# Splitting the hash attention and the tower's hidden features into smaller steps, placed at other points of the program order

### What does this kernel compute?

```python
byte_emb = emb_byte[chars]
hidx = _rolling_hashes(chars)                      # four hashes per byte: windows of 2, 4, 8, 16
scale_embeds = jnp.stack([hash_tables[s][hidx[:, :, s]] for s in range(4)], axis=2)
q = byte_emb @ Wq + bq
scores = jnp.einsum('bte,btse->bts', q, scale_embeds) / jnp.sqrt(jnp.float32(E))
w = jax.nn.softmax(scores, axis=-1)
hash_feat = jnp.einsum('bts,btse->bte', w, scale_embeds)
hash_feat = jax.nn.silu(causal_conv(hash_feat, conv_w) + conv_b)      # depthwise, 4 taps
feat = jnp.concatenate([byte_emb, hash_feat, mf], axis=-1)
h = jax.nn.silu(feat @ Win + b_in)
gates = jax.nn.sigmoid(h @ Wg + bg); drive = (1.0 - gates) * (h @ Wi + bi)
states = gated_scan(gates, drive)                  # along the sequence, in chunks of 32
h = _layer_norm(h + states @ Wo + bo, ln_g, ln_b)
for l in range(3):
    h = h + jax.nn.silu(h @ mlp_w[l] + mlp_b[l])
return h @ Wout + bout
```

### Which lines change?

The gather of a quarter starts as soon as the first hash length has its indices: each length has a PSUM bank and a semaphore count of its own, and the gathers of the first quarter run by length. `windows` is cut in two (up to the exponential, and behind it), `hidden` in three (transposes, convolution, projection). For sequence 0 the parts follow one another as before; for sequence 1 they are laid between the steps `tail` and `setup` of sequence 0, and `tail` of sequence 1 now begins behind all of `setup` of sequence 0. The buffer `la` of the layer norm no longer shares memory with `prod`. The arithmetic is the same.

```diff
 PROLOGUE = (
-    ("windows", 0, 0), ("hidden", 0, 0), ("windows", 0, 1), ("hidden", 0, 1), ("tail", 0, 0), ("tail", 0, 1),
-    ("tail", 0, 2), ("windows", 1, 0), ("tail", 0, 3), ("tail", 0, 4), ("tail", 0, 5), ("hidden", 1, 0), ("tail", 0, 6),
-    ("tail", 0, 7), ("windows", 1, 1), ("tail", 0, 8), ("hidden", 1, 1), ("setup", 0, 0), ("setup", 0, 1),
-    ("tail", 1, 0), ("setup", 0, 2), ("setup", 0, 3), ("tail", 1, 1), ("setup", 0, 4), ("tail", 1, 2), ("setup", 0, 5),
-    ("setup", 0, 6), ("tail", 1, 3), ("tail", 1, 4), ("tail", 1, 5), ("tail", 1, 6))
+    *(step for c in range(NC) for step in (
+        ("windows", 0, c, 0), ("windows", 0, c, 1), ("hidden", 0, c, 0), ("hidden", 0, c, 1), ("hidden", 0, c, 2))),
+    ("tail", 0, 0), ("tail", 0, 1), ("tail", 0, 2), ("windows", 1, 0, 0), ("tail", 0, 3), ("windows", 1, 0, 1),
+    ("tail", 0, 4), ("tail", 0, 5), ("hidden", 1, 0, 0), ("tail", 0, 6), ("hidden", 1, 0, 1), ("tail", 0, 7),
+    ("hidden", 1, 0, 2), ("tail", 0, 8), ("setup", 0, 0), ("setup", 0, 1), ("windows", 1, 1, 0), ("setup", 0, 2),
+    ("windows", 1, 1, 1), ("setup", 0, 3), ("hidden", 1, 1, 0), ("setup", 0, 4), ("hidden", 1, 1, 1), ("setup", 0, 5),
+    ("hidden", 1, 1, 2), ("setup", 0, 6), ("tail", 1, 0), ("tail", 1, 1), ("tail", 1, 2), ("tail", 1, 3), ("tail", 1, 4),
+    ("tail", 1, 5), ("tail", 1, 6))
...
-        la, lb = (prodf[:, i * NT * E:(i + 1) * NT * E].rearrange("p (n e) -> p n e", e=E) for i in range(2))
+        la = sb("la", [P, NT, E])[:]
+        lb = prodf[:, 0:NT * E].rearrange("p (n e) -> p n e", e=E)
...
-            pool.wait_ge(sem("idx"), 1)
-            for n in range(B * NT):
+            for i in range(B * NC):
                 for k in range(NW):
-                    pool.indirect_dma_start(emb[:, n, k, :], None, a["table"],
...
+                    if not i:
+                        pool.wait_ge(sem("idx"), k + 1)
+                    for n in range(i * TC, (i + 1) * TC):
+                        pool.indirect_dma_start(emb[:, n, k, :], None, a["table"],
...
             for k in range(NW):
-                o = bank[1][:, k * B * NT:(k + 1) * B * NT].rearrange("p (b n) -> p b n", b=B)
+                o = bank[4 + k][:, 0:B * NT].rearrange("p (b n) -> p b n", b=B)
                 mm(o, band[:, 0, k, :], xcol[:, :, 1:NT + 1], start=True, stop=False)
-                last = mm(o, band[:, 1, k, :], xcol[:, :, 0:NT], start=False, stop=True)
-            last.then_inc(sem("pe_hash"), 1)
+                mm(o, band[:, 1, k, :], xcol[:, :, 0:NT], start=False, stop=True).then_inc(sem("pe_hash"), 1)
...
-            dve.wait_ge(sem("pe_hash"), 1)
-            link(v.tensor_copy(hi32[:].rearrange("p k n -> p (k n)"), bank[1][:, 0:NW * B * NT]))
             for k in range(NW):
-                last = v.tensor_scalar(idx[:, k, :], hi32[:, k, :], MOD - 1, k * MOD, ALU.bitwise_and, ALU.bitwise_or)
-            last.then_inc(sem("idx"), 1)
+                dve.wait_ge(sem("pe_hash"), k + 1)
+                link(v.tensor_copy(hi32[:, k, :], bank[4 + k][:, 0:B * NT]))
+                v.tensor_scalar(idx[:, k, :], hi32[:, k, :], MOD - 1, k * MOD, ALU.bitwise_and, ALU.bitwise_or
+                                ).then_inc(sem("idx"), 1)
...
```

More of the change, by code:

```diff
@@ L419, in _ @@
             after(nc.gpsimd.memset(lnT[E:P, :], 0.0), "lnT_zero", 1)
-            pool.wait_ge(sem("idx"), 1)
-            for n in range(B * NT):
+            for i in range(B * NC):
                 for k in range(NW):
-                    pool.indirect_dma_start(emb[:, n, k, :], None, a["table"],
-                                            bass.IndirectOffsetOnAxis(ap=idx[:, k, n:n + 1].bitcast(U32), axis=0)
-                                            ).then_inc(sem(f"gathered{n // TC}"), 16)
+                    if not i:
+                        pool.wait_ge(sem("idx"), k + 1)
+                    for n in range(i * TC, (i + 1) * TC):
+                        pool.indirect_dma_start(emb[:, n, k, :], None, a["table"],
+                                                bass.IndirectOffsetOnAxis(ap=idx[:, k, n:n + 1].bitcast(U32), axis=0)
+                                                ).then_inc(sem(f"gathered{i}"), 16)
             n_corners = 0
@@ L447, in _, with windows, hidden @@
             act.wait_ge(sem("ld_w"), 16 * 4)
-            def windows(b, c):
-                i = b * NC + c
[L452 to L470, removed]
+            def windows(b, c, k):
+                if k == 0:
+                    i = b * NC + c
+                    act.wait_ge(sem("sc_shift"), i + 1)
+                    af(sc[:].rearrange("p n k -> p (n k)"), sc[:].rearrange("p n k -> p (n k)"), ACT.Exp, "sc_exp",
+                       scale=E ** -0.5)
+            def hidden(b, c, k):
+                i = b * NC + c
+                if k == 0:
+                    act.wait_ge(sem("pe_hfT"), i + 1)
+                    if i == 0:
+                        act.wait_ge(sem("pool_set"), 3)
+                    for half in range(2):
+                        at = KC - 1 - half + c * CT
+                        af(hfT[E * half:E * half + E, b, at:at + CT], bank[1][0:E, :], ACT.Copy, "hfT")
+                elif k == 1:
+                    act.wait_ge(sem("pe_conv"), i + 1)
+                    if i:
+                        act.wait_ge(sem("pe_h0"), i)
+                    af(cf[:], bank[1][0:E, :], ACT.Silu, "cf", bias=col("conv_b", 0, E))
+                else:
+                    act.wait_ge(sem("pe_h0"), i + 1)
+                    af(hT[:, i * CT:(i + 1) * CT], bank[3], ACT.Silu, "h0", bias=col("b_in"))
             def tail(b, k):
@@ L701, in _, with windows @@
             dve.sem_inc(sem("fcols"), 1)
-            def windows(b, c):
+            def windows(b, c, k):
                 i = b * NC + c
                 es = emb[:, i * TC:(i + 1) * TC]
[L707 to L714, removed]
-                over = sm[:].rearrange("p (n o) -> p n o", o=1).to_broadcast([P, TC, NW])
[L716 to L725, removed]
@@ new lines, in windows @@
+                over = sm[:].rearrange("p (n o) -> p n o", o=1).to_broadcast([P, TC, NW])
+                if k == 0:
+                    dve.wait_ge(sem("pe_q"), i + 1)
+                    if i:
+                        dve.wait_ge(sem("hf"), i)
+                    dve.wait_ge(sem(f"gathered{i}"), 16 * NW * TC)
+                    link(v.tensor_tensor(prod[:], es, bank[i % 2 * 2][:, 0:TC * E].rearrange("p (n o e) -> p n o e", n=TC, o=1)
+                                         .to_broadcast([P, TC, NW, E]), ALU.mult))
+                    link(v.tensor_reduce(sc[:], prod[:], AX.X, ALU.add))
+                    link(v.tensor_reduce(sm[:], sc[:], AX.X, ALU.max))
+                    v.tensor_tensor(sc[:], sc[:], over, ALU.subtract).then_inc(sem("sc_shift"), 1)
+                else:
+                    dve.wait_ge(sem("sc_exp"), i + 1)
+                    link(v.tensor_reduce(sm[:], sc[:], AX.X, ALU.add))
+                    link(v.reciprocal(sm[:], sm[:]))
+                    link(v.tensor_tensor(sc[:], sc[:], over, ALU.mult))
+                    link(v.tensor_tensor(prod[:], es, sc[:].rearrange("p n (k o) -> p n k o", o=1)
+                                         .to_broadcast([P, TC, NW, E]), ALU.mult))
+                    if i:
+                        dve.wait_ge(sem("pe_hfT"), i)
+                    v.tensor_reduce(hf[:], prod[:].rearrange("p n k e -> p n e k"), AX.X, ALU.add).then_inc(sem("hf"), 1)
@@ L1011, in _, with windows @@
             pe.wait_ge(sem("onehot"), 2)
-            def windows(b, c):
+            def windows(b, c, k):
                 i = b * NC + c
+                if k:
+                    return
                 for q in ((0, 1) if i == 0 else (i + 1,) if i + 1 < B * NC else ()):
@@ L1022, in windows, with hidden @@
                     last.then_inc(sem("pe_q"), 1)
-            def hidden(b, c):
+            def hidden(b, c, k):
                 i = b * NC + c
[L1027 to L1040, removed]
+                if k == 0:
+                    if i:
+                        pe.wait_ge(sem("h0"), i)
+                    mm(bank[3], gtab[:], onehot[:, i * CT:(i + 1) * CT], start=True, stop=False)
+                    pe.wait_ge(sem("hf"), i + 1)
+                    for n in range(TC):
+                        last = tr_(bank[1][0:E, n * P:(n + 1) * P], hf[:, n, :])
+                    last.then_inc(sem("pe_hfT"), 1)
+                elif k == 1:
+                    pe.wait_ge(sem("hfT"), 2 * (i + 1))
+                    for j in range(KC // 2):
+                        last = mm(bank[1][0:E, :], cdiag[:, j, :], hfT[:, b, c * CT + 2 * j:c * CT + 2 * j + CT],
+                                  start=(j == 0), stop=(j == KC // 2 - 1))
+                    last.then_inc(sem("pe_conv"), 1)
+                else:
+                    pe.wait_ge(sem("cf"), i + 1)
+                    mm(bank[3], c64("winh"), cf[:], start=False, stop=True).then_inc(sem("pe_h0"), 1)
```

### Where does the old version spend its time?

How to read it: one execution, slowest core, us unless ns; L and a number is a source line. 1 busy time by engine, 2 the same in 40 slices (tenths; PEclk the granted TensorE clock), 3 DMA queues, 4 the chain that set the end, 5 groups by cost and what they waited for, 6 DMA issues and landing times.

```text
span 436.2 us, 4949 instructions
## 1 busy us (share of the span) xinstructions
PE 320.9 (74%) x1739; PEld 163.0 (37%) x1741; DVE 233.6 (54%) x686; ACT 177.3 (41%) x288; POOL 79.0 (18%) x87
## 2 busy tenths in 40 slices
PE   3141837618568946497699999999878969995996
PEld 3030313513215732272134334334433432663564
DVE  1686053891728764879946866966821320254121
ACT  0001423005333433044265574675576554443452
POOL 6877777750000010100120000000000000000000
PEclk9999997668956678588559999999999986899799
DMA  5611111100000599609974000000000000000000
GB/s 138 139 25 28 24 27 29 24 18 0 1 0 2 123 227 224 126 29 231 181 200 73 0 2 2 0 2 2 0 2 1 2 0 0 2 13 2 12 13 14
DMA packets 25497, 21.08 MB, mean 48 GB/s; under 512 B 4840, under 2 KB 21564, under 8 KB 25404
## 3 DMA queue, kind: packets, MB, share of 16 engines
q1 hardware_dynamic: 23424, 18.65, 20.8%
q0 software_dynamic: 2048, 2.10, 2.2%
HBM read 12.36 MB, written 8.39 MB: 48 GB/s over the span
## 4 chain that ended last, share of the span: by engine, by line
PE 53%; DVE 18%; POOL 7%; ACT 7%; issue 7%; DMA 6%; SPq 0%; another core or an unknown queue 0%; DVEq 0%; ACTq 0%; POOLq 0%
PE ps L1185 7%; POOL prob L423 7%; PE ps L1219 7%; PE ps L1161 5%; PE ps L1302 4%; PE ps L1318 3%; PE ps L1327 3%; PE ps L992 3%; DMA bias<-skewed 3%; PE ps L1200 2%; PE ps L1036 2%; DMA skewed<-bias 2%; PE ps L1191 2%; ACT bias L445 2%; PE ps L1141 1%
## 5 line engine op out<-in xcount | busy, mean ns | idle before, releaser
L445 ACT ACTIVATE prob<-ps 128x512 f32<-128x512 f32 x128 | 72.5, 595 | 42.7 <-PE ps L1185 37.5
L423 POOL DMA_INDIRECT prob<-in_table,idx x64 | 64.4, 1007 | 22.4 <-issue 19.2
L874 DVE TENSOR_REDUCE mx<-ps 128x1 f32<-128x96 f32 (+6 forms) x56 | 36.7, 655 | 31.7 <-PE ps L1161 31.6
L1185 PE MATMUL ps<-qst,kst 102*128 102x512 bf16 (+9 forms) x232 | 50.0, 296 | 1.2 <-ACT prob L445 0.7
L1161 PE MATMUL ps<-kst,qst 96*128 96x512 bf16 x128 | 45.1, 442 | 6.7 <-DVE mx L880 6.7
L876 DVE TENSOR_REDUCE mx<-ps 128x1 f32<-128x864 f32 (+6 forms) x56 | 36.3, 649 | 3.1 <-DMA bias<-skewed 1.9
L1219 PE MATMUL ps<-prob,vt 128*32 128x512 f32 x256 | 35.7, 633 | 0.0
L445 ACT ACTIVATE bias<-ps,fbi,fsc 128x512 f32<-128x512 f32 x24 | 18.5, 776 | 23.0 <-PE ps L1302 21.8
L434 POOL COPY bias<-pend 64x1024 f32<-64x1024 f32 x4 | 4.1, 1029 | 125.6 <-DMA skewed<-bias 96.0
L445 ACT ACT_TABLE_LOAD x9 | 11.5, 1283 | 37.3 <-DVE sc L716 37.2
L1185 PEld LDWEIGHTS ps<-qst,kst 102*128 102x128 bf16 (+2 forms) x232 | 17.5, 98 | 18.0 <-ACT prob L445 10.2
(11 more groups left out here) (217 smaller groups left out, 514.3 us busy)
## 6 DMA issues: line engine op xcount, KB each, us to landing
skewed<-bias SPq DMA_DIRECT2D x4, 1536.0 KB, 12.2
bias<-skewed SPq DMA_DIRECT2D x8, 512.0 KB, 8.1
query_key_parts<-part SPq DMA_DIRECT2D x6, 256.0 KB, 2.1
qst<-query_key_parts SPq DMA_DIRECT2D x12, 128.0 KB, 6.0
kst<-query_key_parts SPq DMA_DIRECT2D x12, 128.0 KB, 6.8
prob<-in_table,idx POOLq DMA_INDIRECT x64, 2.4
w<-in_w SPq DMA_DIRECT2D x1, 576.0 KB, 13.6
bias<-in_x SPq DMA_DIRECT2D x1, 544.0 KB
```

Source lines behind the costliest of these rows:

```text
L423: pool.indirect_dma_start(emb[:, n, k, :], None, a["table"], bass.IndirectOffsetOnAxis(ap=idx[:, k, n:n + 1].bitcast(U32), axis=0)).then_i ...
L445: nc.scalar.activation(out, in_, func, **kw).then_inc(sem(done), 1)
L874: v.tensor_reduce(mx[:, b, n, h, 0:1], s1024[:, 0:lo], AX.X, ALU.max)
L1185: return mm(o[:, q0 - t0:q1 - t0], kst[0:rows_, b, h, k * P:(k + 1) * P], qst[0:rows_, b, h, q0:q1], start=start, stop=True, skip_group_ch ...
```

### How long did it take before?

| | |
|---|---|
| time, median of 3 runs (lowest, highest) | 439.05 us (434.92, 440.34) |
| the profiled execution, its span | 437.74 us, 436.2 us |
| PE, DVE, ACT, POOL busy | 74%, 54%, 41%, 18% |
| chain of waits by engine | PE 53%, DVE 18%, POOL 7%, ACT 7%, DMA 6%, issue 7% |
| busy from 22 to 93 us (71 us) | PE 33.5, DVE 42.2, ACT 13.7, POOL 54.0 us |
| busy from 93 to 137 us (44 us) | PE 27.8, DVE 22.2, ACT 16.9 us |
| busy from 137 to 186 us (49 us) | PE 33.2, DVE 34.2, ACT 15.4 us |
| busy from 220 to 436 us (216 us) | PE 194.6, DVE 98.0, ACT 117.9 us |

### What was predicted before the run?

Waits between in-order engine lists, no engine full up to 220 us, were taken as the bound. Setup to 140 plus 31 of tail gives 171, VectorE starting about 1 us sooner than 172.02: 437.5 us, range 430 to 443.

### Did it help?

Change in run time: -1.5%.

The changed kernel takes 432.79 us (median of 20 runs, 428.37 to 439.22) against 438.72 us for the kernel before in the same runs (20). The ratio is 0.9846, 95% interval 0.9817 to 0.9875, so it is faster by 1.5%, some 6.8 us.

What follows compares the result with a forecast made beforehand.

Steps and rivals of the forecast that it cites:

- The amount given back: Between sequence 0's norm and the first maximum: most of the 20 us lost again, VectorE starting about 1 us sooner than 172.02.
- Gathers 2.3 us sooner at the second quarter, with tail 0 behind them: Kernel start: first gather near 8 instead of 10.36, so the second quarter, at 54.17 before, and tail 0 come 2.3 us sooner.
- The norm of sequence 0 ends near 114 us: End of sequence 0's layers: with sequence 1's softmax and convolution parts out of the way, near 114 instead of 134.96, 20 us sooner.
- Setup 2 to 6 with the convolution in it takes 25 to 26 us, to about 140 us: Setup of sequence 0, 15 us of nearly dense TensorE before, now carries sequence 1's last convolution: 25 to 26 us.
- The tail of sequence 1 in one line takes 31 us: After all of setup: 14 us from its gates to its norm, then 17.2 us, 31 us in one line, ending at 171.
- The skewed load stops being a limit: Before the first maximum: the load, begun near 137 instead of 151.60, is ready near 157 and no longer holds VectorE.
- Everything behind the first maximum repeats unchanged: From VectorE's first attention step to the end: should repeat as before, so only the time of that start counts.
- Strongest way to the other side: the lone tail at the lower clock, 5 us more: Sequence 1's tail: TensorE, nearly idle in the lone scan, runs the layers at the lower clock; 5 us later, near 443 us.

### Why was the prediction right, and where it was not?

The forecast of 437.5 us was 4.7 us too high; the measured 432.79 us lies in its range of 430 to 443. A gain of 1.5 us was forecast and one of 6.8 us (1.5%) was measured, so it is the width of the range that holds the result. The mechanism held: the layer norm of sequence 0 came 20 us sooner, and most of it was given back because the tail of sequence 1 now runs alone. The amount given back was put too high.

**The main cause.** Up to the first maximum, VectorE's first step of the attention, the program is in the main one line of waits through engines that work in order, and most of what is taken off that line comes back there. The softmax and convolution of sequence 1's first half stood whole in that line, inside the tail of sequence 0. Cutting them up and laying the parts between its steps is what makes the kernel faster: done alone on the kernel before, it started the first maximum 9.49 us sooner (162.53 instead of 172.02 us) and gave a ratio of 0.9856 (0.9782 to 0.993); put back whole in the changed kernel, it started the maximum 7.99 us later than there and gave 1.0023 (0.9988 to 1.0058), the whole gain gone. The separate buffer `la` was in both of these runs, so by itself it does not make the kernel faster. The skewed load is a second path to the first maximum: of the 9.49 us, 8.48 are the earlier end of sequence 1's tail, and 1.0 is a shorter wait for that load.

**Why no more came of it.** The other moves cost about as much as they bring:

| one part | first maximum | ratio to the kernel before |
|---|---|---|
| first half cut up, alone | 9.49 us sooner than before | 0.9856 (0.9782 to 0.993) |
| gathers released by length, alone | 1.67 us sooner than before | 0.9962 (0.9921 to 1.0004) |
| tail of sequence 1 behind setup, alone | 9.77 us later than before | 1.022 (1.017 to 1.0271) |
| second half put back whole in the changed kernel | 4.36 us later than changed | 0.9991 (0.996 to 1.0021) |
| the whole change | 4.93 us sooner than before | 0.9846 (0.9817 to 0.9875) |

Added up, 9.49 + 1.67 - 9.77 + 4.36 = 5.75 us, near the 4.93 of the whole change, but that is in part luck. Three of the parts are measured from the kernel before and one from the changed kernel. Where the programs are still the same, at the start of the first half's softmax, the run with the tail moved was already 1.53 us late and the run with the second half put back 1.43 us early, by the speed of TensorE's products alone; without these two leads the sum is 8.7 us. By the ratios the parts are 6.3, 1.7, 9.7 and 6.4 us, in sum 4.7, against 6.8. So the signs of the three large parts are shown, and their sizes to some 2 us each. Moving the second half into setup is worth 4 to 6 us, but in the changed order it goes with the tail of sequence 1 behind setup, which costs 8 to 10 us: that tail ran in part beside setup, and alone it took 31.5 to 33.4 us.

**Point by point.**

- *Gathers 2.3 us sooner at the second quarter, with tail 0 behind them.* Right at the second quarter: the first gather starts at 8.15 us instead of 10.36, the second quarter's softmax at 52.16 instead of 54.17, 2.0 us sooner. Between the profiles before and after only 0.5 us of this is left at 82.7 us, which looks like a loss on the way, but it is TensorE's speed in the one execution and the other: the projection of the second quarter took 1.12 us before and 2.07 after, the gates' products of sequence 0 1.51 and 1.93, in the same instructions, together 1.4 of the 1.5 us lost. With the gathers alone on the kernel before, sequence 1's tail ended 0.67 us sooner and the maximum started 1.67 us sooner; with them alone put back in the changed kernel, a first gather 3.8 us later (1.6 us of it a later load) came out as 3.7 us at that tail's first product.
- *The norm of sequence 0 ends near 114 us.* Right: 114.71.
- *Setup 2 to 6 with the convolution in it takes 25 to 26 us, to about 140 us.* This is the term that was mis-sized. It took 20.9 us, from 114.71 to the tail's first product at 135.65. To 15 us of setup the forecast added 10 to 11 for the convolution and its projection; in the run with the second half put back, setup without them took 14.0 us, so they added 6.9. Part of this is the clock. The same two products of this half in the kernel before, with 0.50 granted:

```profile
123.33 3.67 PE L1036 MATMUL ps<-hfT,cdiag 128*64 128x512 f32 x4 [1.29 <-ACT hfT L445]
127.77 2.07 PE L1040 MATMUL ps<-cf,w 64*128 64x512 f32 x2 [0.77 <-ACT cf L445]
```

In the changed kernel they took 1.93 and 1.12 us with 1.00 granted, 2.7 us less, and what ScalarE does between them lay beside other products: TensorE was busy 18.6 of the 20.9 us. The forecast had the tail end at 171 us, and it ended at 167.17: this is 3.8 of the 4.7 us by which 437.5 us missed 432.79.

- *The tail of sequence 1 in one line takes 31 us.* Right: 135.65 to 167.17 is 31.5 us. Its two parts were 13.4 us (14 forecast) and 18.1 us (17.2 forecast), so two small errors cancel.
- *The skewed load stops being a limit.* Right: no wait for it is left ahead of the first maximum, and in the run with the second half put back the maximum was 4.36 us later without such a wait either.
- *Everything behind the first maximum repeats unchanged.* Not quite: the profiles differ by 4.93 us at the first maximum and by 7.8 at the end, the timed runs by some 6.8. The instructions are the same there, and TensorE's clock in the two profiled executions is not (0.85 before and 0.92 after over the experts, the eight small networks).
- *Strongest way to the other side: the lone tail at the lower clock, 5 us more.* It happened in part: the output product of the scan took 3.79 us instead of 1.95, with 0.51 granted on average from 149 to 162 us. In the runs with the gathers or with the first half put back, 0.50 lasted to 168 us or longer and the tail took 32.7 to 33.4 us. The longer stretch at the lower clock cost 1 to 2 us more, so the 5 us of the forecast are not seen in any run.

**What stays open.** Why the changed kernel's last part was 3.3 us shorter in its profiled execution. From the first exponential to the end it took 213.6 us; the kernel before and the six kernels of the runs above took 216.6 to 217.1. That TensorE's clock differs there is shown; that the change causes it is not, and the median of its timed runs, 432.79 us, lies above that profiled execution (429.99). No run takes the cut-up first half and the early gathers together and leaves the other moves out; by the first maxima in the table that kernel should be the fastest, which is not shown.

### What carries over to other kernels?

Where engines work in order and each step waits for the next engine, look for a whole step of another chain that stands inside the one that sets the end, and lay its parts into the waits of that chain; price each move alone, since one that costs can hide behind one that pays. Before a chain is moved behind another, ask what it now overlaps: here the move by itself cost 2.2%. A lead seen at one point of two single traces can be gone at the next by the matmul clock alone, so compare several points or several executions.

### What did the runs show of the hardware?

The clock of TensorE came up at very different times in the same sequence of instructions. Around the attention's first exponential TensorE is nearly dense in all eight traces: it is busy in all of the 5 us before it and in 3.28 of the 4 us behind it, with 0.50 (1.2 GHz) granted. Counted from that exponential, the granted clock rose to 1.00 (2.4 GHz) 5.0 us later in the changed kernel, 7.5 to 7.9 us later in the kernel before and in the two runs with the gathers or with the first half put back, and 12.0 to 12.1 us later in the other four. A fixed row further on, where ScalarE copies the next unit's maxima, came 30.5, 31.4 and 33.3 us after that exponential: each microsecond of delay came with some 0.4 us. The first half cut up alone was one of the late ones: its lead of 4.56 us over the changed kernel at the first maximum was 1.9 us at the end of the span.

The granted clock also has to be read with the matmuls beside it. The windows of the kernel before, 54 to 70 us, show 1.00:

```profile
54.00:70.00 16.00, 7.02 (x20) 1.75 (x22) 6.42 (x9) 4.05 (x6) 12.16 (x13) 1.00 0.12 27
```

Yet its timeline has a convolution there near the duration of the lower level: 3.55 us, where such a product took 3.67 us at 123 us with 0.50 granted, and 1.93 us at 126 us in the changed kernel with 1.00 granted:

```profile
63.52 3.55 PE L1036 MATMUL ps<-hfT,cdiag 128*64 128x512 f32 x4 [1.29 <-ACT hfT L445]
67.84 1.12 PE L1040 MATMUL ps<-cf,w 64*128 64x512 f32 x2 [0.77 <-ACT cf L445]
```

Up to the first change in its record the column reads 1.00 in all eight traces, whatever the products do; there the durations decide.

The Trainium skill (TensorE: Matmul & The Clock Gate, Part 1) says that the point at which the clock comes up varies from run to run of one kernel, depending on when the work happens to begin. The traces agree that it varies, by 7 us over one execution each of eight kernels with the same instructions there; what it depends on no run here shows. The same part warns that recorded clock events cannot be fully trusted and should be checked against something else; the convolution at 3.55 us beside a reading of 1.00 agrees.
